# Expert weights carried in the scattered rows, and softmax inverses spread through DRAM

**Profile.** One profiled execution on the slowest core, in us unless ns is written; L12 is line 12 of the kernel. 1 busy time (PEld: TensorE's weight loads), 2 busy tenths in 40 slices (PEclk: granted clock), 3 DMA queues, 4 the chain that ended last, 5 costly groups with the idle time before them and its releaser, 6 DMA issues. The chain is left out here.

```text
span 895.7 us, 22501 instructions
## 1 busy us (share of the span) xinstructions
PE 828.4 (92%) x8495; PEld 688.8 (77%) x8495; DVE 670.5 (75%) x1871; ACT 591.1 (66%) x1798; POOL 398.2 (44%) x358
## 2 busy tenths in 40 slices
PE   8899999999999999999999999999999988599375
PEld 7787888888788878887888788878887768477163
DVE  4786566887888788878887888788878748377055
ACT  3588667866786678677967796779677741045342
POOL 3644332366336633663457346724672442146300
PEclk9799999999999999999999999999999999899699
DMA  8812030204020301120001000100020379592485
GB/s 308 278 42 72 1 95 2 72 21 127 15 67 30 78 21 53 46 59 2 2 4 27 1 2 4 27 2 2 3 27 2 128 210 326 132 269 72 170 305 205
DMA packets 51403, 74.11 MB, mean 83 GB/s; under 512 B 10675, under 2 KB 43811, under 8 KB 51168
## 3 DMA queue, kind: packets, MB, share of 16 engines
q1 hardware_dynamic: 38400, 61.69, 21.1%
q10 hardware_dynamic: 7088, 6.88, 3.8%
q0 software_dynamic: 5808, 4.09, 1.6%
HBM read 50.49 MB, written 34.66 MB: 95 GB/s over the span
## 5 line engine op out<-in xcount | busy, mean ns | idle before, releaser
L660 ACT ACTIVATE probs<-sc,neg_max 128x256 f32<-128x256 f32 x512 | 236.6, 492 | 6.1 <-DVE neg_max L812 5.5
L604 ACT ACTIVATE probs_t<-tb 128x512 f32<-128x512 f32 x256 | 139.6, 594 | 101.6 <-PE tb L1345 100.3
L518 POOL TENSOR_TENSOR rope_a<-rope_a,rope_b 128x512 f32<-128x512 f32 x80 | 103.1, 1289 | 224.0 <-DVE rope_b L799 224.0
L805 DVE TENSOR_REDUCE row_max<-sc 128x4 f32<-128x1024 f32 x128 | 156.0, 1219 | 35.3 <-PE sc L1333 35.3
L1345 PE MATMUL tb<-ident,probs 128*128 128x128 f32 x1024 | 139.2, 277 | 9.5 <-issue 5.5
L1345 PEld LDWEIGHTS tb<-ident,probs 128*128 128x128 f32 x1024 | 111.9, 141 | 22.5 <-issue 13.7
L1359 PE MATMUL tb<-probs_t,v 128*64 128x256 f32 x1024 | 124.6, 385 | 0.0
L1382 PE MATMUL op<-wo,heads_t 128*128 128x256 f32 x512 | 122.2, 382 | 0.8 <-DVE heads_t L835 0.8
L205 POOL TENSOR_TENSOR q_t<-rope_a,q_t 128x512 fp32r<-128x512 f32 x64 | 82.7, 1292 | 89.4 <-ACT q_t L637 89.3
L660 ACT ACTIVATION_READ_ACCUMULATOR probs<-sc,neg_max 128x1 f32 x512 | 115.5, 226 | 0.0
L1333 PE MATMUL sc<-k_t,q_t 32*128 32x256 f32 x3072 | 110.8, 289 | 0.0
(11 more groups left out here) (207 smaller groups left out, 1436.5 us busy)
## 6 DMA issues: line engine op xcount, KB each, us to landing
expert_rows_out<-zero SPq DMA_DIRECT2D x8, 1536.0 KB, 6.5
w_gate_up<-in_w_gate_up SPq DMA_DIRECT2D x16, 768.0 KB, 9.8
gathered<-expert_rows_out SPq DMA_DIRECT2D x8, 1536.0 KB, 8.6
w_down<-in_w_down SPq DMA_DIRECT2D x16, 384.0 KB, 12.6
expert_rows_in<-zero SPq DMA_DIRECT2D x1, 3264.0 KB, 12.9
mod_b<-modulation ACTq DMA_DIRECT2D x8, 384.0 KB, 6.5
rows<-expert_rows_in SPq DMA_DIRECT2D x13, 192.0 KB, 9.0
w_raw<-in_wqkv SPq DMA_DIRECT2D x8, 256.0 KB, 8.4
```

Source lines behind the costliest of these rows:

```text
L518: nc.gpsimd.tensor_tensor(rope_a[:, job.par], rope_a[:, job.par], rope_b[:, job.par], ALU.add).then_inc(roped, 1)
L604: nc.scalar.activation(dst, tb[bank][:, :], ACT.Copy).then_inc(drained[bank], 1)
L660: nc.scalar.activation(probs[:, par, i, h], sc[:, h, i], ACT.Exp, bias=neg_max[:, par, i, h:h + 1], accum_out=row_sum[:, par, i, h:h + 1]) ...
L805: nc.vector.tensor_reduce(row_max[:, par, :, heads].rearrange("p i h -> p h i"), sc[:, heads], AX.X, ALU.max)\
```

**Old kernel.**

| | before |
|---|---|
| time of 3 runs, median | 899.43 us |
| profiled execution, time / span | 897.51 / 895.7 us |
| TensorE busy | 828.4 us (92%) |
| VectorE busy | 670.5 us (75%) |
| ScalarE busy | 591.1 us (66%) |
| GpSimd busy | 398.2 us (44%) |
| 64 widenings of the inverses on ScalarE, mean | 41.7 us, 652 ns |
| 64 copies of the turned inverses on ScalarE, mean | 40.9 us, 639 ns |
| 256 transposes of the inverses on TensorE | 38.4 us |
| 96 match products on VectorE | 33.0 us |
| largest part of the chain that ended last | DMA into `gathered`, 3% of the span |

**Task.**

```python
h = _layernorm(x) * (1 + ca) + sa
x = x + ga * attn(h)        # 32 query heads, 8 key/value heads of 64, window 128, a sink logit per head
h = _layernorm(x) * (1 + cb) + sb
x = x + gb * ffn(h)         # 64 experts of width 96, 6 per token, plus a shared expert
...
probs = softmax(concat([scores, sink]))          # attn: probs @ v, then Wo
...
scores = sigmoid(h @ gate_w)                     # ffn: grouped top-k on scores + bias
topk_w = scores[topk_ids]; topk_w = 2.5 * topk_w / sum(topk_w)
out = (silu(buf @ w_gate) * (buf @ w_up)) @ w_down   # buf: rows placed by expert, 48 slots each
y = segment_sum(out[slot] * topk_w, token)           # + shared expert
```

**Modification.** Two things. (1) The inverse sums, 8 columns, are turned by one transpose placed between the masks and the scores of the next step, copied to 8 rows by VectorE, stored to DRAM and loaded back by a second transfer that repeats each row over 64 partitions. (2) Each scattered row carries the expert weights behind its 256 numbers (352 numbers per row in place of 272). The expert stage applies the weight when it copies out the down product, so the last stage adds unweighted rows. The match products are gone, and the weights are computed ahead of the slots.

```diff
-ROW = M + 16
+META = 16
+TAIL = META + E // 2
+ROW = M + 2 * TAIL
...
-        names += [f"P{h}" for h in range(R)] + ["SUMS", HEADS_UNIT]
+        names += ["SUMS", "P0", "P1", "P2", "P3", HEADS_UNIT]
...
+            def spread_inverse(n):          # SyncE, head of step n+1
+                await_drained(sp, n + 1, "SUMS")
+                sp.dma_start(inv_dram, inv_t[:]).then_inc(inv_out, 16)
+                sp.wait_ge(inv_out, 16 * (n + 1))
+                if n > 0:
+                    sp.wait_ge(heads_done, n)
+                sp.dma_start(sums_t[:], inv_dram.rearrange("(c r) p -> c (r p)", c=2).unsqueeze(1).to_broadcast((2, D, 2 * S)))                    .then_inc(sums_in, 16)
...
-            def widen_inverse(n, par):      # ScalarE
-                act.wait_ge(inv_done, n + 1)
-                nc.scalar.activation(inv_wide[:], inv_sum[:, par].unsqueeze(3).to_broadcast((P, NT, R, D)),
-                                     ACT.Copy).then_inc(inv_wide_done, 1)
...
+            def turned_sums(n):             # VectorE, behind heads_out
+                bank = await_full(dve, n + 1, "SUMS")
+                nc.vector.tensor_copy(inv_t[:], tb[bank][0:R * NT, 0:P]).then_inc(drained[bank], 1)
 
             def heads_out(n):
                 product = await_full(dve, n + 1, HEADS_UNIT)
-                await_drained(dve, n + 1, "SUMS")
+                dve.wait_ge(sums_in, 16 * (n + 1))
...
-            def route_weights(fb, part):    # five operations at l == 6
+            def route_weights(fb):          # five operations at l == 5, ahead of route_slots
+                pick(nc.vector.tensor_tensor(weight[:], sg[:, :, 0:E], sel[:], ALU.mult))
+                pick.ready()
+                pick(nc.vector.tensor_reduce(wsum[:], weight[:], AX.X, ALU.add))
+                pick.ready()
+                pick(nc.vector.reciprocal(wsum[:], wsum[:]))
+                pick.ready()
+                pick(*[nc.vector.scalar_tensor_tensor(tails(fb)[:, :, q, META:],
+                                                      weight[:].rearrange("p i (e q) -> p q i e", q=2)[:, q], ROUTE_SCALE,
+                                                      wsum[:].unsqueeze(2).to_broadcast((P, NT, E // 2)),
+                                                      ALU.mult, ALU.mult) for q in range(2)])
-            def route_match(fb, i):
...
                 if l == 5:
+                    route_weights(fb)
                     route_slots(fb, 0)
                     shared_out(fb)
...
-                if l == 6:
-                    for part in range(5):
-                        route_weights(fb, part)
...
-            def turn_inverse(n):            # TensorE: four transposes late in the step
-                pe.wait_ge(inv_wide_done, n + 1)
+            def turn_sums(n, par):
+                pe.wait_ge(inv_done, n + 1)
+                if tickets.after_values[n + 1, "SUMS"]:
+                    pe.wait_ge(heads_done, n)
                 bank = claim(n + 1, "SUMS")
+                nc.tensor.transpose(tb[bank][0:R * NT, 0:P], inv_sum[:, par], ident[:]).then_inc(filled[bank], 1)
...
+                if exists(n):
+                    masks(n)
+                if exists(n - 1):
+                    turn_sums(n - 1, 1 - par)
                 if exists(n):
                     scores(n, n % HKV // R, par)
...
-                    last = nc.tensor.matmul(... diag[:, s % 2, n, j], gathered[:, s % GATHERS, n, j], ...)
+                    last = nc.tensor.matmul(... ident[:], gathered[:, s % GATHERS, n, j], ...)
...
-                nc.scalar.activation(out_rows[:, a % OUTS].rearrange("s p m -> s (p m)"), pd[a % 2][:], ACT.Copy)\
-                    .then_inc(out_done, 1)
+                for pair in range(CHUNK // 2):
+                    at = a * (CHUNK // 2) + pair
+                    nc.scalar.activation(out_rows[:, a % OUTS, pair], pd[a % 2][:, pair * M:(pair + 1) * M], ACT.Copy,
+                                         scale=meta[:, at, META + at:META + at + 1]).then_inc(out_done, 1)
```

More of the change, by code:

```diff
@@ L61, in __init__ @@
                 self.place(n, name, at % TURN_BANKS)
-                at += 1
+                at += TURN_BANKS if name == "POS" else 1
         for name in ("POS", "COUNT"):
@@ L172, in build @@
             k = dict(
-                x=x, ident=ident, slot_weight=slot_weight,
+                x=x, ident=ident,
                 bo=sa("bo", [P, M]),
@@ L198, in build, with attention @@
             late = {n: c.enter_context(nc.semaphore(n)) for n in ("wo_in", "zero_out", "ffn_in")}
-            attention(nc, t, k, w, early, late, xbuf, ybuf, mod_dram)
-        experts(nc, t, w, early, x, ident, slot_weight, xbuf, ybuf, mod_dram)
+            attention(nc, t, k, w, early, late, xbuf, ybuf, mod_dram, inv_dram)
+        experts(nc, t, w, early, x, ident, xbuf, ybuf, mod_dram)
 def split(dve_or_pool, hi, lo, full):
     return dve_or_pool.tensor_tensor(lo, full, hi.bitcast(F32), ALU.subtract)
-def attention(nc, t, k, w, early, late, xbuf, ybuf, mod_dram):
+def attention(nc, t, k, w, early, late, xbuf, ybuf, mod_dram, inv_dram):
     x, ident = k["x"], k["ident"]
@@ L247, in attention @@
         sink_arg = sb("sink_arg", [P, 2, NT, R])
-        sink_exp = sb("sink_exp", [P, 2, NT, R])
-        row_sum = sb("row_sum", [P, 2, NT, R])
-        inv_sum = sb("inv_sum", [P, 2, NT, R])
+        sink_exp = sb("sink_exp", [P, 2, 2, R // 2, NT])
+        row_sum = sb("row_sum", [P, 2, 2, R // 2, NT])
+        inv_sum = sb("inv_sum", [P, 2, R * NT])
+        inv_t = sb("inv_t", [R * NT, P])
         gate_a = sb("gate_a", [P, 1, M])
@@ L297, in attention @@
         ktop = sb("ktop", [P, NT, 8])
-        match = sb("match", [P, K, E])
         kmiss = sb("kmiss", [P, NT, 8])
@@ L327, in attention @@
             sem(n) for n in ("scores_done", "row_max_done", "neg_max_done", "sink_arg_done", "probs_done", "sink_exp_done"))
-        total_done, inv_done, inv_wide_done, heads_done, op_done = (
-            sem(n) for n in ("total_done", "inv_done", "inv_wide_done", "heads_done", "op_done"))
+        total_done, inv_done, inv_out, sums_in, heads_done, op_done = (
+            sem(n) for n in ("total_done", "inv_done", "inv_out", "sums_in", "heads_done", "op_done"))
         attn_read, bo_step, x1_done, norm_step, h2_scaled, h2_mult, h2_done = (
@@ L826, in inverse_sums @@
                 dve.wait_ge(total_done, n + 1)
-                nc.vector.reciprocal(inv_sum[:, par], row_sum[:, par]).then_inc(inv_done, 1)
+                nc.vector.reciprocal(inv_sum[:, par], row_sum[:, par].rearrange("p c m i -> p (c m i)")).then_inc(inv_done, 1)
+            def turned_sums(n):
+                bank = await_full(dve, n + 1, "SUMS")
+                nc.vector.tensor_copy(inv_t[:], tb[bank][0:R * NT, 0:P]).then_inc(drained[bank], 1)
             def heads_out(n):
                 product = await_full(dve, n + 1, HEADS_UNIT)
-                await_drained(dve, n + 1, "SUMS")
+                dve.wait_ge(sums_in, 16 * (n + 1))
                 if n > 0:
@@ L1045, in route_slots, with tails @@
                     pick(*[nc.vector.max(ktop[:, i], key[:, i]) for i in two])
+            def tails(fb):
+                return h2[:, fb % 2, :, M:].rearrange("p i (q z) -> p i q z", q=2)
             def route_index(fb, part):
@@ L1057, in route_index @@
                     pick(nc.vector.tensor_copy(scatter_index[:], kmiss[:]),
-                         nc.vector.tensor_copy(h2[:, fb % 2, :, M:M + 8], ktop[:]),
-                         nc.vector.tensor_copy(h2[:, fb % 2, :, M + 8], k["token"][:, fb * NT:(fb + 1) * NT]))
+                         nc.vector.tensor_copy(tails(fb)[:, :, :, 0:8], ktop[:].unsqueeze(2).to_broadcast((P, NT, 2, 8))),
+                         nc.vector.tensor_copy(tails(fb)[:, :, :, 8],
+                                               k["token"][:, fb * NT:(fb + 1) * NT].unsqueeze(2).to_broadcast((P, NT, 2))))
                     pick.ready()
                     dve.sem_inc(index_done, 1)
-            def route_weights(fb, part):
+            def route_weights(fb):
+                if fb > 1:
+                    dve.wait_ge(scattered, 16 * NT * K * (fb - 1))
+                pick(nc.vector.tensor_tensor(weight[:], sg[:, :, 0:E], sel[:], ALU.mult))
                 pick.ready()
[L1065 to L1075, removed]
+                pick(nc.vector.tensor_reduce(wsum[:], weight[:], AX.X, ALU.add))
[6 more added lines that the diff above has]
+                                                      ALU.mult, ALU.mult) for q in range(2)])
             def count_scatters():
@@ L1115, in ffn_early @@
                     norm2_shift(fb)
-                if l == 2 and fb > 0:
-                    route_match(fb - 1, 1)
             def ffn_products(b, l, part):
@@ L1175, in step @@
                     heads_out(n - 2)
+                if exists(n - 1):
+                    turned_sums(n - 1)
                 if 0 <= b < B - 1 and l == NORM_AT + 1:
```

(58 more changed lines are left out.)

30 lines of the change are left out of this document (9 added, 21 removed).

**After the run.** 965.85 us (955.54 to 971.97, 4 runs) against 899.64 us before: ratio 1.07, 95% interval 1.061 to 1.079. Slower, as forecast, but far outside the range of 902 to 940 us. The run of 971.97 us counts as a slow one and stands outside the ratio; the median of the other three, 963.98 us, is the changed kernel's time from here on. The profiled execution took 967.72 us, its span 965.9 us.

A forecast was written before the change was run, and what follows sets the result against it. The prediction took TensorE to set the pace of the attention part, so its saved work and new waits count. It summed 899.4 - 22 + 45 to about 922 us, range 902 to 940, with a 0.78 chance of slower.

The forecast's parts named there:

- Each step saves the four transposes, 0.35 us, 22 us in all: Attention steps: TensorE's four transposes of the widened inverses become one, saving 0.35 us per step, times 64 about 22 us.
- TensorE waits for the inverse sums where VectorE is late, 45 us: Transpose ahead of the scores waits for VectorE's inverse sums behind routing work: 6.4 us in each of seven batches, 45 us.
- the small waits: TensorE's waits per routing batch: 1.0 us behind l = 0, about 1.3 us behind the value copies and gate reciprocal.
- The round trip fits: Inverse sums' store to DRAM and load back: has most of a step, about 10 us, and was expected to fit.
- The expert and last stages are nothing net: Stages behind attention: put at nothing net, since the last stage waits for the gathers.

**Why the prediction was wrong.**

The direction was right and the size was not: the kernel lost 64 us (963.98 against 899.64 us), and 22 were forecast. The main cause is that the inverse sums were put on SyncE's queue and through DRAM, with TensorE waiting for them ahead of the scores. With that half of the change alone the kernel took 953.23 us, 53 of the 64 us; with the expert weights in the rows alone it took 905.55 us. For the attention steps the forecast was near, 23 us net against 31 measured. The other 39 us of the 70 by which the profiled execution grew lie where the prediction put nothing, 15 at the start and 24 from the last scores to the end. It weighed the round trip in one sentence, that it has most of a step and fits, and the later stages in another, that they are nothing net; that is the step that failed.

- **"Each step saves the four transposes, 0.35 us, 22 us in all": there, but spent again.** A step without routing work took 9.61 us after and 9.55 before, because the scores now follow the exponentials by way of the sink term, the sum, its reciprocal and the transpose; TensorE is idle for 0.24 us ahead of it. With the transpose turning constants, so that TensorE waits for no inverse sums, that step took 9.22 us, 0.33 us less than before.
- **"TensorE waits for the inverse sums where VectorE is late, 45 us": right mechanism, near in size.** TensorE was idle for 38.0 us in 38 such waits. With l the step's place in its batch of eight: the small waits came out as forecast, mostly 1.1 us behind l = 0 (forecast 1.0) and 1.3 us in all in three other steps (forecast 1.3). The largest was put too high: behind l = 5, where VectorE works out the experts' slots, TensorE waited 2.3 us, and the forecast had 4.1 us. The clock made up for some of it: behind that wait the 48 score products took 2.78 us in place of 1.70. Forecast for the steps was 23 us net, measured 31.
- **"The round trip fits": wrong, and this had three prices.** From the store to VectorE's use it took 8.8 us, and VectorE waited 28 us for it in 27 waits between the first steps and the last. The length was near what the forecast allowed it; the room was smaller: VectorE's copy of the turned sums, which starts the trip, ends 0.9 us behind the start of its work on the heads (720.26 to 721.12 us), so a step of 9.6 us leaves the trip about 8.7 us, an estimate from these rows. The load alone used 6.5 us for 256 KB with 1.8 of the 16 DMA engines busy. Issued as two transfers whose source begins with the 64 repeats, it moved within 1.9 us, the waits behind the start vanished and the kernel took 949.04 us. The steps' part of this price is 10 us; it does not add up with the wait for the inverses: with constants loaded in place of the trip, or constants turned without the wait, the steps lost 10 us less of the 31; with both, 32.6 less. The start is the second price: the first store and load queue behind the 4.3 MB that clear the experts' rows, VectorE waits 10.5 us, and the scores of step 5 are 15.3 us late. With the clearing moved behind the first steps, the step so delayed took 9.47 us in place of 20.94 and the scores of step 5 were 3.8 us late; the kernel still took 961.97 us, because later steps lost it again. The third is at the end of attention: the expert weights are issued right behind the last load, VectorE waits 13.6 us for it, and the attention output comes 7.9 us later. With the load as two transfers these 7.9 us vanish, but the stretches behind give them back: from the last scores to the end that kernel took 202.2 us, the changed one 203.8, the one before 179.9. So cutting this price alone brings next to nothing.
- **"The expert and last stages are nothing net": wrong.** SyncE loads the expert weights too, in program order behind the last spread. They went out at 776 us, 16 us ahead of the last attention output; before the change it was 31 us. The kernel before with nothing changed but a delay of these loads, to 11 us ahead of the output, took 910.52 us, 10.5 us more: the stretch from the last attention output to the first turned rows grew from 37.7 to 46.6 us, as long as in the changed kernel, and the experts lost 3.9 us. The last stage took 2.6 us less in the changed kernel, but not with the expert weights alone; that term was near nothing as forecast.

What stays open: of the 24 us from the last scores to the end, the late weight loads alone account for up to 13. Of the 9.7 us that the experts lost, 5.8 are not told apart. The longer rows are at most a small part of it: alone they did not lengthen that stage (65.7 us, as before), and with the inverse sums changed alone, on the short rows, it took 72.7 us, 7.0 more than before.

A page of the Trainium skill bears on the slow load: "DMA: Bandwidth & Descriptors", in "Why a DMA increments its semaphore by 16 and not by 1", says that a transfer runs on the largest number of engines, up to 16, that divides the slowest dimension of both its access patterns. The load's source began with 2, each half of the split one with 64; by that rule it is two engines against sixteen. The trace agrees on the two (0.11 of 16 is 1.8 engines), and for the split it shows up to 0.83 of 16, 13 engines, so more than two transfers of two engines each could keep busy; all sixteen at once it does not show.

**What to carry to other kernels.**

A DMA that replaces engine work is also an entry in its issuing engine's program and queue. Before counting what it frees, list what else that engine issues, what lies ahead of the new transfer at the start and what it holds back at the end, and take the trip's length from a row of the same shape, not from its bytes. When TensorE is busy throughout, a removed product is only a gain if nothing new is waited for in its place: ask at which step the new input is made, and on which engine it stands last in line. And two waits that can stand in for each other have to be cut together as well as one by one before their price is seen. A gain in one stretch counts only when the time to the end shrinks with it.

**What the runs showed of the hardware.**

- A load of 256 KB that repeats two rows of 2 KB over 64 partitions each moved 40 GB/s with 0.11 of the DMA engines busy; as two transfers, each beginning with the 64 repeats, the same bytes moved within 1.9 us, at 138 GB/s and with up to 0.83 of the engines busy.
- A 4 KB store to DRAM was complete, and the next transfer issued, 1.2 us after its issue (721.15 to 722.35 us). Behind the 4.3 MB on the same queue it took 13.5 us (38.68 to 52.15).
- TensorE's granted clock fell behind a short wait. In the step behind l = 5 TensorE was busy 1.21 us of the 3.50 us up to 501.5 us, at a granted clock of 1.00 (2.4 GHz); the 48 score products behind the wait then took 2.78 us, 1.70 before, at a granted clock of 0.55, most of it at the lower level, 1.2 GHz. Over the 8 us from 500 us on it was 0.79.

```profile
498.00:501.50 3.50, 1.21 (x11) 0.81 (x9) 3.11 (x12) 0.00 (x0) 1.44 (x2) 1.00 0.00 0
501.50:504.30 2.80, 2.80 (x50) 2.51 (x49) 0.59 (x2) 0.00 (x0) 2.19 (x3) 0.55 0.08 22
500.00:508.00 8.00, 6.63 (x78) 6.29 (x79) 5.35 (x13) 2.29 (x7) 2.96 (x3) 0.79 0.09 25
```
